# Part of the first layer's edge sum as dense products against a node table held in SBUF, with the rest of its rows scaled on ScalarE and x1 kept in DRAM

### What is the reference?

```python
h  = relu(layernorm(x))
x1 = x + h @ W_self + segment_sum((h @ W_nb)[src] * edge_weight[:, None], dst) + bias
h2 = relu(layernorm(x1))
r  = silu(silu(silu(edge_attr_16 @ M1) @ M2) @ M3)            # per edge, for layer 2
# layer 2: gathers up(h2)[src], weighs it by r @ M4 and edge_attr_4, segment_sum over dst,
# then products, a norm over the nodes and the residual
out = x1 + layer2(h2, ...)
```

### Which lines change?

202 units of 1,024 edges become 166 gathered ones and 288 chunks of 128 edges (nine groups of 32) that are summed without a gather. For a chunk VectorE builds three bf16 one-hot tiles (by src modulo 128, times the weight split into three bf16 parts) and a 343-column one-hot tile (by src divided by 128, and by dst within seven of the chunk's first). Three bf16 products give a 128 x 49 x 7 piece of the adjacency matrix `A`, which VectorE adds into SBUF. At the end of a group 49 tiles of h, now left in SBUF, are multiplied by the 49 tiles of `A` (136 columns), and the result is added to `acc`. Nine groups are interleaved with 18 gathered units each; four gathered units remain.

Other parts: the window of a gathered unit is 64 columns; the one-hot is built in one operation without weights; ScalarE multiplies each gathered 128x256 tile by its weights in place before TensorE reads it; the radial network still has 202 turns, 22 in each group; x + h W_self + bias goes to DRAM (`x1_tab`) in 50 tiles of 125 rows and is loaded again by the middle stage; the checks of `dst` cover the chunks as well; the third part of `acc` is cleared by ScalarE at the start of the second edge stage instead of by GpSimd in the middle one.

```diff
-WU = 128
+WU = 64
+GC = 32
+GE = GC * P
+DW = 7
+WG = 136
+HB = -(-N // P)
+CW = HB * DW
+U = 18
+NPER = 9
+VU = U + GE // (2 * SC)
+LEFT = NU - NPER * VU
+R1 = (NPER * U + LEFT) // 2
+BUILDS = (2, 3, 2, 3, 2, 3, 2, 3, 2, 3, 2, 3, 2, 0, 0, 0, 0, 0)
+STEPS = (2, 1, 2, 1, 2, 1, 2, 1, 2, 1, 2, 1, 1, 1, 0, 1, 0, 1)
+HIS = (0, 0, 0, 0, 0, 0, 0, 0, 0, 0, 0, 0, 0, 9, 10, 10, 10, 10)
+TILED = (1, 3, 5, 7, 9)
...
 # GpSimd
+                    with pool.Fori(0, R1) as k:
+                        for s in range(2):
+                            pool.wait_ge(idx_in[s], use * 16 + 16)
+                            for j in range(2):
+                                pool.wait_ge(summed1[s][j], use)
+                                for g in range(G):
+                                    q = j * G + g
+                                    pool.indirect_dma_start(
+                                        out=rows_1[:, s, q, :], out_offset=None, in_=h_tab, ...
...
 # ScalarE
+                def weigh(use, k9, i, j):
+                    s = i % 2
+                    if j == 0:
+                        act.wait_ge(wgt_in[s], use * 16 + 16)
+                    act.wait_ge(got1[s][j], k9 * (16 * G) + 16 * G)
+                    for g in range(G):
+                        q = j * G + g
+                        last = nc.scalar.activation(rows_1[:, s, q, :], rows_1[:, s, q, :], ACT.Copy, scale=wgt[:, s, q:q + 1])
+                    last.then_inc(weighed[s][j], 1)
...
+                        for i in range(U):
+                            for j in range(2):
+                                weigh(use, k9, i, j)
+                                if j < STEPS[i]:
+                                    m = V_SUM[i] + j
+                                    steps(k, m)      # Silu of z1, Silu of the previous z2
+                                    rest(k, m)       # Silu of z3 two turns back, store
+                            if HIS[i]:
+                                act.wait_ge(a_read, (pz * NPER + k) * S_UNITS + (i - S_FROM + 1))
+                                zero(H_SUM[i], H_SUM[i + 1])
...
 # TensorE
+                def chunk(k, c):
+                    pe.wait_ge(chunk_hot, pz * NH + k * GC + (c + 1))
+                    pe.wait_ge(chunk_added, (pz * NPER + k) * GC + c)
+                    for w in range(3):
+                        mm = nc.tensor.matmul(a_ps, hot_lo[:, c % 2, w, :], hot_col[:, c % 2, 0:CW], start=(w == 0), stop=(w == 2))
+                    mm.then_inc(chunk_ps, 1)
+
+                def dense(k, i):
+                    if i == S_FROM:
+                        pe.wait_ge(chunk_added, (pz * NPER + k) * GC + GC)
+                        pe.wait_ge(dense_added, pz * NPER + k)
+                    for h in range(H_SUM[i], H_SUM[i + 1]):
+                        for half in range(2):
+                            mm = nc.tensor.matmul(dense_ps[:, half, :], h_st[:, h, half * P:(half + 1) * P], A[:, h, :], ...)
+                    mm.then_inc(a_read, 1)
...
+                            for j in range(2):
+                                for _ in range(spot[j]):
+                                    chunk(k, c)
+                                    c += 1
+                                m = V_SUM[i] + j
+                                if j < STEPS[i]:
+                                    step_a(k, m)     # products z1 of a turn, z2 of the one before
+                                sums(use, i, j)      # waits for weighed[s][j]
+                                if j < STEPS[i]:
+                                    step_b(k, m)     # transpose for the next turn, product z3
...
 # VectorE
+                    nc.vector.tensor_tensor(hot_u[:, s], bc(ps[:, IOTA, 0:WU], 1, 8), bc(rel_1, 2, WU), ALU.is_equal).then_inc(hot1[s], 1)
...
+                def chunk_one(k, c, fresh=False):
+                    if not fresh:
+                        dve.wait_ge(chunk_ps, (pz * NPER + k) * GC + (c - 1))
+                    lo, col, w = cols[:, 0, c % GC:c % GC + 1], cols[:, 1, c % GC:c % GC + 1], cols[:, 2:5, c % GC:c % GC + 1]
+                    for n in range(3):
+                        nc.vector.tensor_scalar(hot_lo[:, c % 2, n, :], ps[:, IOTA, 0:P], lo, w[:, n, :], ALU.is_equal, ALU.mult)
+                    nc.vector.tensor_scalar(hot_col[:, c % 2, 0:CW], ps[:, IOTA, 0:CW], col, None, ALU.is_equal).then_inc(chunk_hot, 1)
+
+                def chunk_add(k, c):
+                    n = (pz * NPER + k) * GC + c
+                    o = dve.value_load(off_i[0:1, ds(k * GC + c, 1)], min_val=0, max_val=WG - DW)
+                    if c == 0:
+                        dve.wait_ge(a_zero, (pz * NPER + k) * S_UNITS + 1)
+                    dve.wait_ge(chunk_ps, n + 1)
+                    dve.wait_ge(chunk_added, n)
+                    to = A[:, :, ds(o, DW)]
+                    nc.vector.tensor_tensor(to, to, a_ps.rearrange("p (h w) -> p h w", w=DW), ALU.add).then_inc(chunk_added, 1)
...
 # middle stage
-                pool.wait_ge(t_nb, CH)
-                pool.wait_ge(t_h, 4 * before[CH])
-                pool.wait_ge(t_x2st[0], 16 * CH)
-                nc.gpsimd.memset(acc[:, 2, :], 0.0).then_inc(s_clear, 1)
...
+                for c in range(CHUNKS):
+                    t0, n = 2 * before[c], 2 * PAIRS[c]
+                    sp.dma_start(X[:, t0:t0 + n, :], rows(x1_tab, t0, n)).then_inc(t_x1[c], 16)
```

More of the change, by code:

```diff
@@ L29 @@
 SROWS = NSC // 4
-WU = 128
+WU = 64
 W = 32
+GC = 32
[7 more added lines that the diff above has]
+VU = U + GE // (2 * SC)
+OFF = NPER * GE // (2 * SC)
+LEFT = NU - NPER * VU
+R1 = (NPER * U + LEFT) // 2
+DC = NPER * GC
+DROWS = OFF // 2
+TR = 125
+NTR = N // TR
+BUILDS = (2, 3, 2, 3, 2, 3, 2, 3, 2, 3, 2, 3, 2, 0, 0, 0, 0, 0)
+STEPS = (2, 1, 2, 1, 2, 1, 2, 1, 2, 1, 2, 1, 1, 1, 0, 1, 0, 1)
+HIS = (0, 0, 0, 0, 0, 0, 0, 0, 0, 0, 0, 0, 0, 9, 10, 10, 10, 10)
+TILED = (1, 3, 5, 7, 9)
+S_FROM = HIS.index(9)
+S_UNITS = U - S_FROM
 T = 50
@@ L42 @@
 BN = 320
-assert sum(PAIRS) * 2 == T and max(PAIRS) * 2 <= TC
-assert T == NCH * TC and TC % 2 == 0 and 0 < LAST < P and NT < ROUNDS - 1
+assert sum(PAIRS) * 2 == T and max(PAIRS) * 2 <= TC - 2
+assert T == NCH * TC and TC % 2 == 0 and 0 < LAST < P
 assert NU % 2 == 0 and SROWS * 4 == NSC and SC // 2 < ETAIL < SC
+assert len(BUILDS) == len(STEPS) == len(HIS) == U and U % 2 == 0 and VU % 2 == 0 and LEFT == 4
+assert sum(BUILDS) == GC and sum(STEPS) == VU and sum(HIS) == HB and STEPS[S_FROM:].count(2) == 0
+assert NTR * TR == N and NPER * len(TILED) + LEFT + 1 == NTR and OFF % 2 == 0
+MT = 8
+HALF = -(-N // WU)
+PASSES = (2 * HALF, -(-N // W))
 def bc(ap, axis, n):
@@ L130, in build @@
         npass = sb("npass", [1, 2], I32)
+        off_i = sb("off_i", [1, DC], I32)
+        gb_i = sb("gb_i", [1, NPER + 1], I32)
+        start_i = sb("start_i", [1, 1], I32)
+        turns = sb("turns", [1, 2])
+        below = sb("below", [P, 1])
         mv = sb("mv", [P, T, 6])
@@ L167, in build @@
         neg = work[:, T * D + 8 * R:T * D + 8 * R + 8].bitcast(I32)
-        win_i = work[:, T * D + 256:T * D + 256 + WU].bitcast(I32)
+        win_i = work[:, T * D + 256:T * D + 256 + CW].bitcast(I32)
+        chk_c = mlp[0:DROWS, 0:4 * SC].rearrange("p (q e) -> p q e", q=4 * SC // P).bitcast(I32)
+        cb_i = mlp[0:1, 2048:2048 + DC].bitcast(I32)
+        cb_f, off_f = (work[0:1, T * D + 640 + k * DC:T * D + 640 + (k + 1) * DC] for k in range(2))
+        zeros = acc[:, 0, 0:(NPAD - N) * D // P]
         wts = [(ws_sb[:, :, :], w_self.rearrange("(k p) n -> p k n", p=P)), (bias_sb[:, :], bias.unsqueeze(0))]
@@ L348, in _ @@
                 step(nc.vector.tensor_reduce(small[0:SROWS, 20:21], high_u, AX_X, ALU.add))
-                nc.vector.tensor_tensor(small[0:SROWS, 20:21], small[0:SROWS, 20:21], small[0:SROWS, 21:22], ALU.add).then_inc(s_chk, 1)
+                step(nc.vector.tensor_tensor(small[0:SROWS, 20:21], small[0:SROWS, 20:21], small[0:SROWS, 21:22], ALU.add))
+                nq = 4 * SC // P
+                first_c, high_c, low_c = (work[0:DROWS, T * D + 1216 + k * nq:T * D + 1216 + (k + 1) * nq] for k in range(3))
@@ new lines, in _ @@
+                nc.vector.tensor_copy(first_c, chk_c[:, :, 0]).then_inc(s_v0, 1)
+                nc.vector.tensor_reduce(high_c, chk_c, AX_X, ALU.max).then_inc(s_v0, 1)
+                nc.vector.tensor_reduce(low_c, chk_c, AX_X, ALU.min).then_inc(s_v0, 1)
+                count[0] += 3
+                step(nc.vector.tensor_copy(cb_f, cb_i))
+                nc.vector.tensor_tensor(high_c, high_c, first_c, ALU.subtract).then_inc(s_v0, 1)
+                nc.vector.tensor_tensor(low_c, first_c, low_c, ALU.subtract).then_inc(s_v0, 1)
@@ new lines, in _ @@
+                nc.vector.tensor_copy(gb_i[:, 0:NPER], cb_f[:, 0:DC:GC]).then_inc(s_v0, 1)
+                count[0] += 3
+                step(nc.vector.tensor_tensor(off_f.rearrange("o (g c) -> o g c", c=GC), cb_f.rearrange("o (g c) -> o g c", c=GC),
```

(137 more changed lines are left out.)

623 lines of the change are left out of this document (445 added, 178 removed).

### What did one profiled run look like?

How to read it: one execution, slowest core, us unless ns; L and a number is a source line. 1 busy time by engine, 2 the same in 40 slices (tenths; PEclk the granted TensorE clock), 3 DMA queues, 4 the chain that set the end, 5 groups by cost and what they waited for, 6 DMA issues and landing times. The chain is left out here.

```text
span 4431.5 us, 82646 instructions
## 1 busy us (share of the span) xinstructions
PE 3599.8 (81%) x21904; PEld 2706.3 (61%) x21904; DVE 2611.9 (59%) x6836; ACT 1707.6 (39%) x5748; POOL 3153.5 (71%) x3289
## 2 busy tenths in 40 slices
PE   3777777777677777677899999999999999999974
PEld 2555555555555555555666666666666666666654
DVE  4333333333333333333688888888888888888866
ACT  3111111111111111111655555555555555555532
POOL 6777777777777777776377777777777777777712
PEclk9999999999999999999999999999999999999997
DMA  6555555555555555554544444444444444444423
GB/s 203 151 153 150 153 150 153 151 153 144 138 139 138 138 139 138 139 138 123 202 132 133 133 131 133 133 133 133 133 133 133 133 133 132 133 133 133 133 81 117
DMA packets 662021, 617.92 MB, mean 139 GB/s; under 512 B 447802, under 2 KB 505591, under 8 KB 661256
## 3 DMA queue, kind: packets, MB, share of 16 engines
q0 software_dynamic: 156208, 424.62, 34.0%
q1 hardware_dynamic: 475980, 139.93, 13.4%
q10 hardware_dynamic: 29808, 53.06, 3.1%
HBM read 531.61 MB, written 85.70 MB: 139 GB/s over the span
## 5 line engine op out<-in xcount | busy, mean ns | idle before, releaser
L462 POOL DMA_INDIRECT work<-h_tab,work x1616 | 1531.8, 948 | 520.2 <-issue 491.5
L462 POOL DMA_INDIRECT work<-up_tab,work x1616 | 1542.9, 955 | 496.6 <-issue 458.0
L941 ACT ACTIVATE work<-work 128x64 f32<-128x64 f32 x4848 | 1201.3, 334 | 849.9 <-DMA work<-up_tab,work 849.9
L632 PE MATMUL ps<-work 128*128 128x128 f32 x6464 | 856.7, 288 | 521.1 <-DMA work<-h_tab,work 521.1
L632 PEld LDWEIGHTS ps<-work 128*128 128x128 f32 x6464 | 782.5, 198 | 669.8 <-DMA work<-h_tab,work 559.9
L969 PE MATMUL ps<-mlp,work 128*128 128x128 f32 x3232 | 763.1, 318 | 152.4 <-DVE work L1013 142.4
L956 PE MATMUL ps<-m_diag,work 128*128 128x512 f32 x1616 | 806.6, 622 | 9.4 <-DMA work<-r_tab 9.4
L969 PEld LDWEIGHTS ps<-mlp,work 128*128 128x128 f32 x3232 | 492.7, 192 | 480.3 <-issue 295.0
L582 DVE TENSOR_TENSOR acc<-acc,ps 128x256 f32 x202 | 85.2, 422 | 975.5 <-PE ps L632 975.5
L972 PE MATMUL ps<-mlp,work 128*128 128x32 f32 x3232 | 628.7, 277 | 0.0
L500 DVE TENSOR_SCALAR work<-ps,work 128x128 f32<-128x128 f32 x1616 | 533.4, 402 | 12.4 <-DVE work L485 0.4
(11 more groups left out here) (183 smaller groups left out, 2848.9 us busy)
## 6 DMA issues: line engine op xcount, KB each, us to landing
r_tab<-work ACTq DMA_DIRECT2D x202, 256.0 KB, 2.4
work<-r_tab SPq DMA_DIRECT2D x202, 256.0 KB, 3.1
work<-h_tab,work POOLq DMA_INDIRECT x1616, 2.7
work<-up_tab,work POOLq DMA_INDIRECT x1616
mlp<-in_edge_attr SPq DMA_DIRECT2D x201, 64.0 KB
work<-in_src SPq DMA_DIRECT2D x402, 4.0 KB, 1.7
work<-in_dst SPq DMA_DIRECT2D x402, 4.0 KB
h_tab<-work SPq DMA_DIRECT2D x10, 640.0 KB, 6.7
```

The source lines that it names most:

```text
L462: pool.indirect_dma_start(out=rows_g[:, s, q, :], out_offset=None, in_=table, in_offset=bass.IndirectOffsetOnAxis(ap=idx[:, s, q:q + 1], a ...
L632: mm = nc.tensor.matmul(ps[:, 6 + s, half * WU:(half + 1) * WU], rows_g[:, s, q, half * P:(half + 1) * P], hot_u[:, s, q, :], start=(q == ...
L941: last = nc.scalar.activation(x1s[:, j, v, g, :], rows_g[:, s, q, (v + 1) * C:(v + 2) * C], ACT.Copy, scale=sh[:, s, a:a + 1])
```

### How long did it take before?

| what | value |
| --- | --- |
| time, median of 3 | 4425.1 us (4424.49 to 4427.12) |
| profiled execution | 4433.25 us, span 4431.5 us |
| PE busy | 3599.8 us, 81% |
| POOL busy (DMA-issuing DMA_INDIRECT on GpSimd) | 3153.5 us, 71% |
| DVE busy | 2611.9 us, 59% |
| ACT busy | 1707.6 us, 39% |
| gathers from `h_tab` / from `up_tab` | 1616 / 1616 |
| HBM traffic | 531.61 MB read, 85.70 MB written, mean 139 GB/s |

### What was predicted before the run?

The prediction took the first edge stage to be bound by GpSimd issuing gathers, and still so after the change. 4425 - 366 for gathers + 20 for late halves + 20 outside the stage = 4099, rounded up to 4105 us, range 4062 to 4200.

### What happened to the run time?

Slower: a run takes 3.2% more time than it did.

The changed kernel takes 4567.15 us (median of 4 runs, 4565.49 to 4576.55) against 4425.62 us before: a ratio of 1.0324, 95% interval 1.0306 to 1.0342. It is 141.5 us slower where 4105 us were forecast. The profiled execution has a span of 4563.7 us, 132.2 us more than before's.

A forecast was written before the change was run, and what follows sets the result against it.

The forecast's parts named there:

- 366 us off: First edge stage: 36 units, 288 gathers, taken out at 1.27 us each take 366 us off the path.
- added 40 us: Two allowances: 20 us for units with a half summed late, and 20 us outside the first edge stage.
- tied in order: First edge stage: TensorE, VectorE and ScalarE depend on each other's order; 20 us for units with a half summed late.
- The estimate of 9.6 us a gathered unit: TensorE, first edge stage: sums 3.6, radial network 3.4, tiles 0.5, dense products 1.3, chunk products 0.8 us; gathers take 10.1.
- 95% full: First edge stage: TensorE would be 95% full while GpSimd should still set the pace.
- 6 to 7 us a unit: First edge stage: ScalarE's work for each gathered unit comes to 6 to 7 us.
- The rival named: First edge stage: the chunks' VectorE-TensorE-VectorE chain stretches a unit over 12.4 us; at 12.6, near 4,480 us; slower 0.04.
- Outside the stage: Outside the first edge stage: 8 us for a longer start, 12 us for reloading x1 in the middle stage, plus clearing.

The follow-up runs named there:

- both orders: Changed kernel with the second half's scaling ahead of the Silu of z3 in one-turn units and the x1 store behind the next unit's scaling: 4233.31 us, ratio 0.956.

### Why was the prediction wrong?

The prediction was 4105 us (4062 to 4200) with 0.94 on faster; the kernel took 4567 us. It took 366 us off for gathers that are no longer issued and added 40 us. The step that failed is the 20 us allowed for TensorE, VectorE and ScalarE being "tied in order", for units in which half of the gathered rows is summed late. That took 432 us: so much went when ScalarE no longer scaled the rows. The other 30 us of the error are in the saving on the gathers and in small terms.

- **Main cause.** ScalarE scales the gathered rows in place between other work, in program order. In a unit with one turn of the radial network it does the second half's scaling behind the Silu of z3, the network's third product. For that it waits until TensorE has computed z3, and right then TensorE needs the scaled rows. TensorE waits 2.3 to 2.6 us seven times in a group, and after 59 of 65 such waits the granted clock fell to 0.50, mostly for some 7 us. With only this order on ScalarE changed the kernel took 4268 us, 299 us less; with the weights put back into VectorE's one-hot and nothing scaled on ScalarE, the dense part kept, it took 4135 us, 432 us less. Nine useless products put into six of the seven waits brought 145 us, at a mean clock of 0.98 instead of 0.88: the low clock costs by itself. By TensorE's rows the 432 us are about 250 us of more busy time for the same products, some 210 us of it by the lower clock, and about 175 us of idle time.
- **The gathers taken out.** The 288 gathers taken out were priced at 1.27 us each, 366 us, which holds only while GpSimd sets the pace. With no scaling on ScalarE the kernel is 292 us faster than before, and GpSimd's busy and idle time over the gathers fell from 2052 to 1755 us, nearly the same 297 us. The other 69 us are longer gaps between the gathers that are left (1.32 us each with its gap, 1.27 before). GpSimd's idle time apart from issuing is 106 us there and 29 us before, most of it behind the loads of `src`; what holds those up, a fuller TensorE perhaps, was not tested.
- **TensorE's work.** The estimate of 9.6 us a gathered unit was near: 9.9 us busy with no scaling on ScalarE. The amount of work did not end the stage by itself: with the same work it became 299 and 432 us shorter. (Leaving out 88 of a group's 98 dense products won only 42 us of their 186, but waits grew and the clock fell further, so that says less.) But 95% full meant that hardly any wait could be absorbed, and the clock was taken as given. Before, TensorE idled 26% of the stage at a mean clock of 0.98; its clock fell at times as well, behind waits of some 2 us, but a burst of sums that then took 3.45 us and not 2.05 was followed by a shorter wait for the next gather. In the changed kernel little hides it: the same work took 11.4 us a unit.
- **ScalarE's total.** 6 to 7 us a unit was a little high (930.7 us busy in 161.5 units is 5.8 us), and said nothing of the wait: ScalarE was idle 56% of the time and still late, since it had to do its work in one order. The chain z2, Silu, z3, Silu, scaling, sums was not followed through one unit.
- **The rival named**, with 0.04 on slower, was a unit stretched to over 12.4 us by the chunks' chain from VectorE to TensorE and back, in order with the radial network and the scaling. The unit came, at 13.0 us, and the order with the scaling made it so; the chunks' chain did not: TensorE's waits before chunks come to 23 us in the whole stage, and are the same 23 us in the kernel with no scaling on ScalarE, whose unit takes 10.4 us.
- **Outside the stage** 20 us were allowed for the start, the middle stage and the clearing. The start grew by 1.3 us and the stretch from the last gather of one stage to the first of the next by 10.4 us, while the rest became 4 us shorter: 8 us in all.

### What carries over to other kernels?

Before work is moved to an engine because that engine has time, follow one unit through its program order: what does it wait for right before the moved work, and who waits for that? Put work that another engine needs at once ahead of anything that waits for that engine. A total of busy time can't show this. When TensorE comes near full, cost its waits twice, once as idle time and once as the same work at half clock afterwards; where a wait can't be avoided, try something in it: here even useless products paid. And look at the trace when a number comes out as expected: with both orders the time was right and the reason was not.

### What did the runs show of the hardware?

Waits of 2.3 to 2.6 us for scaled rows on a TensorE that is otherwise nearly always busy were followed by a granted clock of 0.50, 1.2 GHz, in 59 of 65 cases in the changed kernel, mostly for some 7 us. The kernel before has such falls too, 25 of them and shorter (some 3 us), where a wait reaches about 2 us (its timeline, first row; the second burst, after a shorter wait, is not slowed). There they cost nothing that shows, since TensorE waits for gathers again soon after, and GpSimd issues these with 0.3 us between them throughout:

```profile
1404.20 3.45 PE L632 MATMUL ps<-work 128*128 128x128 f32 x16 [2.10 <-DMA work<-h_tab,work]
1414.10 2.05 PE L632 MATMUL ps<-work 128*128 128x128 f32 x16 [1.70 <-DMA work<-h_tab,work]
```

But the length of the wait alone does not decide: with the scaling moved ahead of the Silu of z3 a fall came behind a wait of 1.18 us, and in the changed kernel one of 2.35 us was followed by none. What does was not settled. Useless products kept the clock up: nine of them in each of 54 waits, and the kernel was 145 us faster. And halving the moved columns of the sums from 128 to 64 left a burst of sixteen at 1.7 to 1.9 us from start to next start at full clock, where it was 1.8 to 1.9 us before: its length did not go by the moved columns. The sixteen weight loads, which both kernels have alike, fit it with 0.11 to 0.12 us each; no run changed them.
